# A graph network on one core: key rows made on the engines instead of loaded, table fills in pieces, source norms remade

**Profiler page.** How to read it: one execution, slowest core, us unless ns; L and a number is a source line. 1 busy time by engine, 2 the same in 40 slices (tenths; PEclk the granted TensorE clock), 3 DMA queues, 4 the chain that set the end, 5 groups by cost and what they waited for, 6 DMA issues and landing times. The chain is left out here.

```text
span 6000.1 us, 85249 instructions
## 1 busy us (share of the span) xinstructions
PE 4156.4 (69%) x24252; PEld 3236.5 (54%) x24252; DVE 4045.4 (67%) x19392; ACT 3464.4 (58%) x8552; POOL 3899.8 (65%) x3227
## 2 busy tenths in 40 slices
PE   6337676776566666877775988888688886554554
PEld 4225555555455454765663666666477675343444
DVE  7447787776698775765664877777588886444443
ACT  0027676766576665765664767677488786232332
POOL 6766677662376665666664677776367774766765
PEclk9758888788688777998886999999799998676676
DMA  9935766664487765566665676776355552433332
GB/s 241 321 107 153 200 177 190 179 171 131 128 223 194 191 172 149 149 184 177 182 165 158 178 200 189 198 207 154 89 132 132 125 130 51 145 109 110 121 110 69
DMA packets 778478, 958.28 MB, mean 160 GB/s; under 512 B 126370, under 2 KB 474924, under 8 KB 777938
## 3 DMA queue, kind: packets, MB, share of 16 engines
q1 hardware_dynamic: 277544, 445.43, 22.8%
q0 software_dynamic: 224000, 235.91, 22.6%
q10 hardware_dynamic: 276460, 271.51, 14.0%
HBM read 411.76 MB, written 546.79 MB: 160 GB/s over the span
## 5 line engine op out<-in xcount | busy, mean ns | idle before, releaser
L1038 POOL DMA_INDIRECT node<-sage_comb,leadd x400 | 648.5, 1621 | 428.6 <-DMA node<-sage_comb,leadd 296.6
L1038 POOL DMA_INDIRECT node<-gcn_comb,leads x200 | 325.1, 1625 | 227.1 <-ACT gcn_comb L1061 104.4
L1038 POOL DMA_INDIRECT sums<-mean_comb,leads x200 | 329.9, 1650 | 174.7 <-DMA sums<-mean_comb,leads 98.7
L1038 POOL DMA_INDIRECT sums<-mlp_same,leadd x200 | 324.8, 1624 | 130.2 <-issue 57.9
L354 PE MATMUL final_p<-ident,final_h 128*128 128x128 f32 x400 | 95.8, 410 | 349.7 <-ACT final_h L348 134.9
L484 POOL DMA_INDIRECT sage_agg<-node,gidx x200 | 208.1, 1041 | 193.9 <-POOLq L780 104.1
L354 PE MATMUL gcn_p<-ident,gcn_dh 128*128 128x128 f32 x792 | 138.8, 313 | 280.5 <-ACT gcn_dh L348 280.5
L354 PE MATMUL sage_p<-ident,sage_dh 128*128 128x128 f32 x924 | 172.2, 319 | 213.6 <-ACT sage_dh L348 204.6
L348 ACT ACTIVATE sage_dh<-sage_dx,sage_dn_shift,sage_dn_rstd 128x128 f32<-128x128 f32 x616 | 253.0, 482 | 82.0 <-DVE sage_dn_shift L337 81.4
L1928 POOL DMA_INDIRECT out<-final_y,final_rows_s x200 | 204.2, 1021 | 141.3 <-DVE final_y L2081 82.9
L361 PE MATMUL gcn_p<-wT,gcn_dhT 128*128 128x128 f32 x1056 | 212.0, 329 | 118.4 <-ACT gcn_dhT L913 75.2
(11 more groups left out here) (350 smaller groups left out, 16419.0 us busy)
## 6 DMA issues: line engine op xcount, KB each, us to landing
node<-b ACTq DMA_DIRECT2D x50, 2048.0 KB
sums<-zero_row ACTq DMA_DIRECT2D x100, 1024.0 KB
node<-zero_row ACTq DMA_DIRECT2D x50, 1152.0 KB
sage_krow<-key_rows SPq DMA_DIRECT2D x100, 256.0 KB, 5.6
sage_dx<-in_x SPq DMA_DIRECT2D x77, 256.0 KB, 6.6
out<-sage_dy SPq DMA_DIRECT2D x77, 256.0 KB, 3.8
gcn_dx<-in_x SPq DMA_DIRECT2D x66, 256.0 KB, 8.6
out<-gcn_dy SPq DMA_DIRECT2D x66, 256.0 KB, 6.0
```

The costliest lines, as they stand in the source:

```text
L1038: pool.indirect_dma_start(table, bass.IndirectOffsetOnAxis(ap=leads[:, i * G + c, t:t + 1], axis=0), e.comb[c][:, t, :], None, element_off ...
```

**Starting point.**

- time, median of 3: 5944.01 us (5940.93 to 5975.46)
- the profiled execution: 6001.9 us, span 6000.1 us
- instructions: 85,249
- busy: PE, DVE, POOL, ACT: 69%, 67%, 65%, 58%
- bytes moved by DMA: 958.28 MB, 778,478 packets
- granted TensorE clock, mean: 0.836 of full

**Reference program.**

```python
h = relu(layernorm(x));  x = x + L0(h)          # gcn: weighted segment sum over edges
h = relu(layernorm(x));  x = x + L1(h)          # SAGE twice: mean of neighbours, two matmuls each
h = relu(layernorm(x));  x = x + L2(h)          # message MLP on edges, mean, update MLP, layernorm
h = relu(layernorm(x));  x = x + L3(h)          # mean of neighbours, two matmuls, relu
def _sage_conv(x, src, dst, W_l, W_r, b, num_nodes):
    agg = jax.ops.segment_sum(x[src], dst, num_segments=num_nodes)
    deg = jax.ops.segment_sum(jnp.ones((src.shape[0],), x.dtype), dst, num_segments=num_nodes)
    return (agg / jnp.maximum(deg, 1.0)[:, None]) @ W_l.T + b + x @ W_r.T
```

**Change tried.** The rows of keys in gcn, sage1 and sage2 are no longer loaded by DMA: TensorE transposes each of the chunk's four key columns, read as a 128x128 broadcast, into PSUM, and ScalarE copies the 512 columns to the same buffer. The fills are cut into pieces of 256 KB, issued by SyncE after named steps of the chunk, instead of one DMA per chunk on ScalarE's queue. The `sums` table is filled by column halves: the first half in sage1 and sage2, the second in mlp. The source rows' relu(layernorm) is not stored in mlp and read in final any more; final computes it again from x2. All slots in TIMES are new; of that table only the periods are shown.

```diff
@@ -46,150 +46,158 @@
 TIMES = {
-    "gcn": (8877, (
+    "gcn": (8968, (
...
-    "sage1": (6708, (
+    "sage1": (6440, (
...
-    "sage2": (6746, (
+    "sage2": (6501, (
...
-    "mlp": (9000, (
+    "mlp": (8994, (
...
-    "mean": (6895, (
+    "mean": (6594, (
...
     "final": (7700, (
...
@@ -454,7 +461,7 @@
         self.bcol = sb("bcol", [P, 3], F32)
         self.brow = sb("brow", [P, 5, D], BF16)
         self.b12 = sb("b12", [P, 2 * D], F32)
-        self.zero = sb("zero_row", [P, CH], F32)
+        self.zero = sb("zero_row", [P, W1], F32)
         self.ones = sb("ones", [P, P], BF16)
         self.gamma = sb("gamma", [P, D], F32)
         self.beta = sb("beta", [P, D], F32)
@@ -465,18 +472,15 @@
         self.leadd = sb("leadd", [P, NCH, T], I32)
 
 
-def fill_rows(eng, table, a, b, row, filled, c):
-
-    to = table[:, a:b].rearrange("(c p z) f -> c p z f", p=P, z=ZR)[c]
-    eng.dma_start(to, row.unsqueeze(1).to_broadcast([P, ZR, b - a])).then_inc(filled, 16)
-
-
-def fill_half(eng, table, k, half, filled, c):
-
-    w = ZR * D
-    to = table.rearrange("(c p z) f -> c p (z f)", p=P, z=ZR)[c][:, half * w:(half + 1) * w]
-    eng.dma_start(to.rearrange("p (n f) -> p n f", f=CH),
-                  k.zero[:, :].unsqueeze(1).to_broadcast([P, w // CH, CH])).then_inc(filled, 16)
+def fill_rows(eng, table, a, b, row, filled, c, z=0, rows=ZR):
+
+    to = table[:, a:b].rearrange("(c p z) f -> c p z f", p=P, z=ZR)[c][:, z:z + rows, :]
+    eng.dma_start(to, row.unsqueeze(1).to_broadcast([P, rows, b - a])).then_inc(filled, 16)
+
+
+def fill_nodes(steps):
+
+    return [Node(f"fill{q}", SYNC, 100, after=((step, 0, 0),), main=False) for q, step in enumerate(steps)]
 
 
 def gather(pool, out, table, idx, signal, offset=0):
@@ -979,6 +984,12 @@
     return tb.key_rows[n].rearrange("(c t) q -> c (t q)", t=T)[i * G + c].partition_broadcast(P)
 
 
+def spread_keys(nc, k, ps, i, c, key):
+
+    return tiles(lambda t: nc.tensor.transpose(ps[:, t * P:(t + 1) * P], field(k, i, c, key)[:, t:t + 1].to_broadcast([P, P]),
+                                               k.ident[:, :]))
+
+
 def load_keys(sp, e, tb, key, i, c):
     sp.dma_start(e.krow[c][:, :], key_row(tb, key, i, c)).then_inc(e.krow_in[c], 16)
@@ -996,7 +1007,8 @@
 
 def match_keys(nc, dve, k, e, i, c, key, weight):
 
-    dve.wait_ge(e.krow_in[c], (i + 1) * 16)
+    if not e.spread:
+        dve.wait_ge(e.krow_in[c], (i + 1) * 16)
     dve.wait_ge(e.done[c], e.at.before(i, "match"))
     tiles(lambda t: nc.vector.tensor_scalar(e.same[c][:, t, :], key_half(e, c, t), field(k, i, c, key)[:, t:t + 1],
                                             weight[:, t:t + 1], ALU.is_equal, ALU.mult)).then_inc(e.done[c], 1)
@@ -1067,14 +1078,13 @@
     with ExitStack() as ctx:
         sb, sem, banks = phase_tools(ctx, nc, "gcn")
         L = range(G)
+        FILL = ("weigh", "x_mean_var", "x_norm", "y", "lead", "match", "combine", "keep")
         nodes = ([Node("weigh", VECTOR, 550, after=(("fetch3", 1, 0),))]
                  + ln("x_")
                  + [Node("y", VECTOR, 1100, after=(("put_y", 1, 0),)), Node("put_y", SYNC, 450, after=(("y", 0, 0),), main=False)]
                  + fetch_nodes(4, "y")
-                 + [Node("lead", VECTOR, 2100, after=(("get_keys", 1, 0), ("add1", 1, 0))), Node("dup", VECTOR, 160), Node("leader", VECTOR, 160),
-                    Node("fill", SCALAR, 450, after=(("leader", 0, 0),), main=False)]
-                 + edge_tail(False, None, bank="edge")
-                 + [Node("get_keys", SYNC, 450, after=(("match", 0, 0),), main=False)])
+                 + [Node("spread", TENSOR, 480, take="edge"), Node("krow", SCALAR, 500, give="edge"), Node("lead", VECTOR, 2100, after=(("add1", 1, 0),)), Node("dup", VECTOR, 160), Node("leader", VECTOR, 160)]
+                 + edge_tail(False, None, bank="edge") + fill_nodes(FILL))
         for n in nodes:
             assert n.take in (None, "edge")
         streams = []
@@ -1102,20 +1112,20 @@
                 if s >= G:
                     return dense_sync(sp, dn, inp, out, name, i, s - G)
                 c = s
+                if name.startswith("fill"):
+                    q = int(name[4:])
+                    sp.wait_ge(e.done[c], at.after(i, FILL[q]))
+                    fill_rows(sp, tb.node, W1, WT, k.b12[:, :], e.filled, i * G + c, 2 * q, 2)
                 if name == "put_y":
                     sp.wait_ge(e.done[c], at.after(i, "y"))
                     sp.dma_start(chunk_rows(tb.yd, i, c), flat(y[c][:, :, :])).then_inc(e.kept[c], 16)
-                if name == "get_keys" and not is_last(i):
-                    sp.wait_ge(e.done[c], at.after(i, "match"))
-                    load_keys(sp, e, tb, 0, i + 1, c)
-
-            for c in L:
-                load_keys(sp, e, tb, 0, 0, c)
+
             for d in range(len(dn.slots)):
                 dense_sync(sp, dn, inp, out, "first", 0, d)
             rounds(step, plan)
             for c in L:
                 sp.wait_ge(e.kept[c], RD * 16 + 1)
+            sp.wait_ge(e.filled, NCH * len(FILL) * 16)
             for d in range(len(dn.slots)):
                 dense_sync(sp, dn, inp, out, "end", RD, d)
@@ -1182,11 +1192,11 @@
                     return dense_scalar(nc, act, k, dn, name, i, s - G)
                 c = s
                 norm_scalar(nc, act, e.done[c], at, i, "x_", name, e.b[c], k.eps[:, :], h[c], x[c], ACT.Relu)
-                if name == "fill":
-                    fill_rows(act, tb.node, W1, WT, k.b12[:, :], e.filled, i * G + c)
+                if name == "krow":
+                    act.wait_ge(e.done[c], at.before(i, name))
+                    nc.scalar.activation(e.krow[c][:, :], e.p[c][:, :], ACT.Copy).then_inc(e.done[c], 1)
                 edge_scalar_tail(nc, act, e, name, i, c, e.comb[c][:, :, 0:D])
             rounds(step, plan)
-            act.wait_ge(e.filled, NCH * 16)
 
         @block.tensor
         def _(pe):
@@ -1194,6 +1204,10 @@
                 if s >= G:
                     return dense_tensor(nc, pe, k, dn, plan, e, name, i, s - G)
                 c = s
+                if name == "spread":
+                    wait_bank(pe, plan, e, dn, i, c, name)
+                    pe.wait_ge(e.done[c], at.before(i, name))
+                    spread_keys(nc, k, e.p[c], i, c, KS).then_inc(e.done[c], 1)
                 if name == "combine":
                     wait_bank(pe, plan, e, dn, i, c, name)
                     pe.wait_ge(e.done[c], at.before(i, name))
@@ -1208,6 +1222,7 @@
     with ExitStack() as ctx:
         sb, sem, banks = phase_tools(ctx, nc, "sage1")
         L = range(G)
+        FILL = ("x1", "combine")
         nodes = (ln("x_", after=(("get_xs", 1, 0),), norm_after=(("put_h", 1, 0),))
                  + [Node("counts", VECTOR, 160, after=(("fetch1", 1, 0),)),
                     Node("root", SCALAR, 300), Node("self", VECTOR, 1100),
@@ -1216,10 +1231,8 @@
                  + fetch_nodes(2, "x1")
                  + ln("h_")
                  + [Node("put_h", SYNC, 900, after=(("h_norm", 0, 0),), main=False),
-                    Node("lead", VECTOR, 2100, after=(("get_keys", 1, 0), ("add1", 1, 0))), Node("dup", VECTOR, 160), Node("leader", VECTOR, 160),
-                    Node("fill", SCALAR, 450, after=(("leader", 0, 0),), main=False)]
-                 + edge_tail(True, SCALAR)
-                 + [Node("get_keys", SYNC, 450, after=(("match", 0, 0),), main=False)])
+                    Node("spread", TENSOR, 480), Node("krow", SCALAR, 500), Node("lead", VECTOR, 2100, after=(("add1", 1, 0),)), Node("dup", VECTOR, 160), Node("leader", VECTOR, 160)]
+                 + edge_tail(True, SCALAR) + fill_nodes(FILL))
         every = banks(8)
         e = EdgeSide(sb, sem, k, [nodes] * G, every[0:5])
         dn = Dense(sb, sem, k, "sage1", every[5:8], False, TENSOR)
@@ -1244,6 +1257,10 @@
                 if s >= G:
                     return dense_sync(sp, dn, inp, out, name, i, s - G)
                 c = s
+                if name.startswith("fill"):
+                    q = int(name[4:])
+                    sp.wait_ge(e.done[c], at.after(i, FILL[q]))
+                    fill_rows(sp, tb.sums, 0, D, k.zero[:, 0:D], e.filled, i * G + c, 4 * q, 4)
                 if name == "get_xs" and not is_last(i):
                     sp.wait_ge(e.done[c], at.after(i, "self"))
                     load_xs(i + 1, c)
...
@@ -1360,14 +1377,14 @@
     with ExitStack() as ctx:
         sb, sem, banks = phase_tools(ctx, nc, "sage2")
         L = range(G)
+        FILL = ("mix", "combine")
         nodes = ([Node("turn", TENSOR, 440, after=(("get_h", 1, 0),)),
                   Node("get_h", SYNC, 450, after=(("turn", 0, 0),), main=False),
                   Node("hT", SCALAR, 590), Node("mix", TENSOR, 1800, after=(("fetch1", 1, 0),))]
                  + fetch_nodes(2, "mix")
```

(67 more changed lines are left out.)

**Effect.** The kernel now needs 4.6% less time.

The changed kernel took 5691.98 us (median of 4, 5681.09 to 5694.09) beside 5959.74 us for the kernel before in the same series: a ratio of 0.9543, 95% interval 0.9495 to 0.9591. The profiled execution had a span of 5691.1 us.

A forecast was written before the change was run, and what follows sets the result against it. No engine was taken to fill a stage; in the SAGE stages GpSimd's in-order queue was nearest to a bound, 53 us a round. The sum was 5944 - 139 + 28 = 5833 us; predicted 5835, range 5740 to 5960.

The forecast's parts named there:

- nothing for gcn: In gcn, the first stage, the prediction counted a change of 0 us.
- nothing for mean: The mean stage, "merely reordered", was counted as 0 together with mlp.
- nothing net for final: Final: about 111 us more ScalarE work, nearly as much on VectorE, against 88.8 us of norm waits removed; 0 net.
- The term for the SAGE stages: In sage1 and sage2, about half of GpSimd's waits for its own transfers would go, gaining 139 us.
- a charge of 28 us: 600 TensorE transposes (192 us) and 150 ScalarE copies (88 us) sit mostly in idle time; a tenth charged, 28 us.
- Mlp, for which the prediction put nothing: Mlp inherits fills but loses a store; counted as 0 together with mean.
- The rival: Fills in 512-byte packets crowd SyncE's queue and final's longer chain shows: near 6030 us; slower by over 1%: 0.14.

**Why the prediction was wrong.**

The prediction was 5835 us, 5740 to 5960; the kernel took 5692. The direction was right, the size not: 109 us were forecast against 5944, and 268 came against 5960.

**The main cause, which the prediction did not price, is the new order of the engines.** With the new slots, and the sizes and queues of fills, key loads and norms as before, the kernel took 5752 us against 5980 (ratio 0.9624, interval 0.9593 to 0.9654); the whole change has 0.9543. That took 111 us off gcn, 100 off final, 44 off sage2 and 20 off mean, and added 42 to mlp; sage1's 8 us more are within the noise. Of gcn's 111 some 57 to 61 may belong to where the whole fills were placed in that run, and not to the order of the engines (see gcn below). The rest of the 228, some 165 us or more by subtraction, is the order, and final alone, which has no fills, shows 100 of it.

**The step that failed: nothing for gcn, nothing for mean, nothing net for final.** For gcn the prediction gave no reason; mean it called "merely reordered", though all slots were new in every stage. For final it had the right wait in hand, TensorE's 88.8 us for the loaded norms in 650 us, but set it off in full against a longer chain for the norms remade in the kernel. The runs showed that both halves of this were wrong: with the norms still loaded, the new slots alone removed that wait and took final from 903 to 803 us, and remaking the norms then cost 6 us. The added work was also smaller than the 111 us that the prediction gave ScalarE and "nearly as much" VectorE: 92 and 62 us (271 to 362, 404 to 466).

In final the busiest engine was GpSimd at 603.54 us of 902.90. Its 600 transfers, at 0.97 us each (1.00 in the mean) and 0.30 us from one to the next, are 76 to 78 us a round; the stage ran at 88.8. The chain that ended last shows what set that pace: once a round it went through the reload of one chunk's norms and TensorE's wait for it. A third of GpSimd's transfers left out of the old kernel took 7 us off final (903 to 896, the loop still 88.7); left out of the changed kernel they took it from 810 to 680. The new order broke the loop. By the slots of both kernels, a chunk's last step in final starts 13 to 22 us before its first TensorE step of the next round in the old order and 22 to 37 in the new, which leaves more time for the reload, or for the remade norm in the changed kernel; this gap was not varied alone. Now GpSimd's queue sets the pace. The Trainium skill says, in "Perfetto Trace Analysis", section "Identifying the Most-Contended Engine", to optimize the engine with the highest occupancy first. In the old final stage taking 200 of 600 transfers off that engine, GpSimd, gained 7 us, so as a call to take work off it the measurement decides against it. The Trainium skill's next section in "Perfetto Trace Analysis", "Optimization Strategy", asks what ends the gaps on that engine; the trace agrees with it here: 101 us of GpSimd's gaps waited for VectorE and TensorE, and the new order took 100 us off the stage.

**The term for the SAGE stages was right in size, in part by luck.** The prediction counted 139 us gained, half of GpSimd's waits for its own transfers, as fills and key loads leave the DMA engines, against a charge of 28 us for the new work on TensorE and ScalarE. The stages got 57 and 80 us shorter, 136 together, and the waits of the scatter-adds fell by 134 (296.6 to 162.3). The mechanism is borne out for the larger part: of the 136, the new slots alone gave 36 (8 lost in the first, 44 gained in the second) and took the waits to 234.7, and fills and keys together gave the other 100 and took them to 162.3. With the other parts of the change in place, the pieces and the halved fill bytes are worth 24 and 30 us, the engine-made keys 28 and 18. Nothing gave the factor of a half, and the part that is due to the order was not in the sum. The charge for 600 transposes and 150 copies was not measured alone: only its balance with the loads was, and making the keys on the engines gains 30 us in gcn, 28 and 18 here.

**Mlp, for which the prediction put nothing, got 68 us longer.** Whole fills in the earlier stages and none in mlp take it from 1087.5 to 1053.3, so filling the second half of the table there costs 34 us (32 in the old order). The rest, 34 us, stands in the kernel whose fills alone are as before. The reordering alone, with the norms stored as before, made mlp 42 us longer. What in the new order costs this was not tried. The traces give one trail: VectorE waited once, 28.8 us, for the dense chunks' rows in the old order, ten times and 53.8 us in the new with the fills as before, and ten times and 78.5 us in the changed kernel, where the pieces stand in the same queue.

**gcn: the prediction put nothing, and 121 us went.** It named the move of the fills off ScalarE's queue but gave it no price. In the old order cutting and moving them took 61 us off gcn, and the trace before has 57.2 us in which ScalarE idled behind its own queue, the second of two 2 MB fills holding it for up to 8.4 us. With the new slots the same whole fills, still on ScalarE's queue, block nothing (longest issue 0.54 us), and the pieces gain nothing: 1068.9 against 1068.2 us. There the fills were issued at a step of each chunk that keeps them 8.9 us or more apart. Those steps lie far apart in the old order too, so moving the fills there might have freed the queue without any other new slot; this was not tried. What is shown is that pieces and spread fills remove the same wait. About 50 us more went with the new slots. Of that remainder only this is shown: VectorE's busy share rose from 78% to 86% in the middle of the stage (600 to 1400 us before, 600 to 1300 after), and neither before nor after does GpSimd set the pace, since 180 transfers fewer left 1190 and 1067 us as they were. Which wait paces gcn now stays open. The Trainium skill, "DMA: Bandwidth & Descriptors", section "Issuing engines are not separate DMA queues", says that another issuing engine saves only the time on the sequencer that starts a DMA, which is usually small beside the DMA itself. Here that time was 0.52 us for a fill alone and 6.3 to 8.4 us close behind another, and the 57.2 us above came of it.

**The rival did not come.** The prediction's slower way, near 6030 us, was fills in 512-byte packets on a crowded SyncE queue, and a longer chain in final. Packets did rise from 778,478 to 906,492, and mlp paid 34 us for the fills it inherited, but the SAGE stages gained 54 from the same cut. With key loads in that queue as well, the pieces cost gcn 21 us (1078 to 1099). Remaking the norms in final cost 6 us: 804 with them loaded, 810 with them made.

**What to carry to other kernels.**

Where no engine is near 100% in a stage, ask for the loop before the load: take the chain that ended last, find the step that comes back at a constant distance, and compare that distance with the busiest engine's time for one round; the difference is what reordering can give (here 88.8 against 76 to 78 us, 110 to 130 us in ten rounds, and 100 us came). Two parts of a change that take away the same wait do not add up, so price each with the other in place. A run that undoes a part has to put it somewhere in the order, and that place is a change of its own. Leaving out a third of an engine's work is a cheap test of whether that engine sets the pace, and doing it in both kernels shows whether the pace changed hands.

**What the runs showed of the hardware that was not expected.**

A DMA of 2 MB in 1 KB packets took 0.52 to 0.54 us to issue from ScalarE's queue every time when 50 of them stood 8.9 us or more apart, with the new slots. In the kernel before it took 6.3 to 8.4 us when it came 0.6 to 2.3 us behind another. ScalarE stood still for most of that time, 5.96 us of 7.50 at 630 us.

TensorE's granted clock in gcn rose from a mean of 0.81 to 0.89 while its busy share grew from 70% to 73%, and its busy time fell from 828 to 785 us with 200 more matmuls. The mean is over stretches at its two levels, 1.2 and 2.4 GHz; TensorE idled less in the new kernel, 283 us of the stage against 362. With the new slots alone, and no matmuls added, the clock was 0.88 and the busy time 776 us.
